# Loading a CIN layer's factor tiles from SBUF instead of DRAM, with a reordered head

## The chip, the cores and the metric

The kernel runs on one core of a Trainium2 chip. The metric is the device time of one launch in microseconds (us), as the median of several runs.

## What is computed

A batch of 1024 rows. Each row has 24 ids, which pick one 16-wide embedding from each of 24 tables. A compressed interaction network of three layers follows, and a small dense tower of 208, 512, 256 and 1 columns. In short:

```python
e = stack([tbl_f[ids[:, f]] for f in range(24)], axis=1)          # [1024, 24, 16]
Xk = X0 = e
for W in (W0, W1, W2):                                            # each 64 outputs
    Xk = einsum('bfd,bhd,fho->bod', X0, Xk, W.reshape(24, H_prev, 64))
    outs.append(Xk.sum(axis=2))
h = concatenate([*outs, dense_ctx], axis=1)
h = relu(h @ W_top1 + b_top1); h = relu(h @ W_top2 + b_top2); y = h @ W_top3
```

## The kernel before

The batch is cut into 8 blocks of 128 rows and each block into two units of 64 rows; a unit has 1024 columns (`NT`: 64 rows by 16 embedding elements), held as two halves p of 512.

**Embeddings.** GpSimd gathers rows of the large tables with indirect DMAs into `emb`. For the first two blocks the twelve small tables are not gathered: TensorE spreads the ids (`turn_ids`), DVE compares them to make a one-hot matrix (`find_rows`), TensorE multiplies that with the table held in SBUF (`read_rows`), and DVE picks the right row out of it (`pick_rows`, a product and a reduction). An embedding is split into three bf16 parts (high, mid, low) by ScalarE and DVE in turn (`split_high`, `split_rest`, `split_mid`, `split_low`), and TensorE turns the parts (`turn_xp`) into `xp`, with fields on the partitions.

**Layer 1.** It is symmetric in its two factors. `fill(u, s)` forms with 0/1 columns the sums of all pairs of fields in PSUM, for three groups s of 100 pairs; ScalarE squares them (`square`), and `sum_up(u, s)` contracts the squares with the weights `w0` into `x1`. `copy_x1` puts x1 into the SBUF tile `x1s`, with half p on the partitions 64p to 64p+63.

**Layer 2.** It has 64 x 24 factor pairs. They are formed by DVE as products of 12 pairs of tiles of 128 partitions by 1024 columns: a tile `ta` i (4 per unit) holds 16 rows of x1, each on 8 partitions, and a tile `tb` j (3 per unit) holds 8 fields of x0 repeated 16 times. `multiply(u, i)` makes the products of one i (a group g, six instructions of 512 columns), and `contract(u, q)` multiplies product q = 3i + j with weights `w1` into x2. The products have two buffers of one group each, so DVE can be two groups ahead of TensorE. To spread rows over partitions, ScalarE stores x0 and x1 to DRAM (`store_x0`, `store_x1`), and SP loads them back with a repeating access pattern (lines 324 and 342), 512 KB a tile: in order tb of unit u, then ta of unit u. Each load waits for the store's semaphore, and for the products of the tile that it overwrites (`multiplied`). Unit 0's ta tiles are not loaded: TensorE spreads them into PSUM (`spread_a0`). Unit 0's tb tiles are loaded.

**Layer 3 and the tower.** They use Gram matrices of x2 and x0 (`turn_x0`, `turn_x2`, `build_bd`, `grams`), then `layer3`, `top1`, `top2`, `top3`.

**Order.** Each engine's order is written out by hand. The head (everything up to the first product of unit 0) is one list per engine. After it, TensorE's order goes by the number of the contraction `at` = 12u + q: dictionaries say after which contraction a fill, a sum, a turning or a Gram matrix comes. DVE's order goes by group g with the same dictionaries. For example `turn_xp(2)` comes after contraction 26, and DVE does `reduce_z1(3)`, `reduce_z2(1)` and `split_rest(2)` ahead of group 9 and `split_low(2)` ahead of group 10. `reduce_z2(u)` waits for ScalarE's copy of x2, and so for the unit's last contraction.

In the head TensorE also runs matmuls without a use (`keep_warm`), whose number is given by `WARM`.

Of the kernel before, what the change touches and what calls it, by code (L numbers as in the profile page):

```python
# [23 lines left out]
NU = 2 * NBLK  # L24
# [9 lines left out]
NS = 3  # L34
# [61 lines left out]
WARM = {"split": 6, "xp": 4, "x1": 2}  # L96


def cin_tower(nc, t, out):
    with ExitStack() as ctx:  # L100
# [16 lines left out]
        sel = sb("sel", [P, MASK], BF16)  # L117
        parts = sb("parts", [P, 2, D, NPART, F], BF16)
# [62 lines left out]
        xp_shared = sem("xp_shared")  # L181
        filled = sem("filled")
# [5 lines left out]
        x1_stored = [sem(f"x1_stored_{n}") for n in range(2)]  # L188
# [43 lines left out]
        def x1_stores(u):  # L232
            return 32 * (u // 2 + u % 2)

# [41 lines left out]
        HEAD_BANK = [FB, M1, X2B]  # L276
# [21 lines left out]
        def _(sp):  # L298
# [29 lines left out]
            sp.wait_ge(x0_copied, 1)  # L328
            sp.dma_start(t["x0d"][0, :, :], x0c[:, :]).then_inc(x0_stored[0], 16)
            for u in range(NU):  # L330
                sp.wait_ge(x0_stored[u % 2], 16 * (u // 2) + 16)
# [4 lines left out]
                if u == 0:  # L336
                    continue
# [28 lines left out]
        def _(act):  # L366
# [30 lines left out]
            def square(u, s, bank=FB):  # L397
                act.wait_ge(filled, fills(u, s))
# [4 lines left out]
            def copy_x0(u):  # L403
                act.wait_ge(filled, fills(u, 0))
                act.wait_ge(x0_stored[(u - 1) % 2], 16 * ((u - 1) // 2) + 16)
                nc.scalar.activation(x0c[:, :].rearrange("f (p n) -> f p n", p=2), ps[0:F, FB:FB + 2, :],  # L406
                                     ACT.Copy).then_inc(x0_copied, 1)

            def store_x0(u):
                act.wait_ge(x0_copied, u + 1)  # L410
                nc.scalar.dma_start(t["x0d"][u, :, :], x0c[:, :]).then_inc(x0_stored[u % 2], 16)

            def store_x1(u):
                act.wait_ge(x1_copied, u + 1)
                for p in range(2):
                    nc.scalar.dma_start(t["x1d"][u, :, NH * p:NH * p + NH], x1s[H * p:H * p + H, u % 2, :]
                                        ).then_inc(x1_stored[u % 2], 16)

            def copy_x1(u):
                act.wait_ge(summed, fills(u, NS - 1))  # L420
                if u > 2:
                    act.wait_ge(x1_stored[u % 2], x1_stores(u - 2))
# [721 lines left out]
```

## Time and profile before

| | us |
|---|---|
| median of 3 runs | 392.43 (392.32 to 393.2) |
| the profiled execution | 390.31 |
| its span in the profile | 388.50 |
| TensorE busy in it | 361.8 (93%) |
| DVE busy | 290.1 (75%) |
| ScalarE busy | 169.2 (44%) |

The profile shows one execution. Its span is the time from the first to the last instruction; the difference to the execution's own time lies around it. Times in the views count from the span's start. PE is TensorE, DVE is VectorE, ACT is ScalarE, POOL is GpSimd, SP is SyncE; an engine's name with a q is its queue of DMA issues. In a row of the order of time, the first number is the start, the second the time taken, then the line of the kernel, the operation, what it writes and reads, and the count; the bracket gives the engine's idle time before it and what ended that. TensorE's durations overlap, so that a group is read by its start and its end. PEclk is the granted clock of TensorE, where 1.00 is 2.4 GHz and 0.50 is 1.2 GHz.

### The profile page before, as it was taken

To read this page: it belongs to the slowest core of one execution; us is meant where nothing else is said; L and a number is where in the kernel's file an instruction comes from. 1 tells how busy PE (TensorE), PEld (TensorE's weight loads), DVE (VectorE), ACT (ScalarE), POOL (GpSimd) and SP (SyncE) were. 2 spreads that over 40 slices of the span, in tenths; PEclk is the share of its full clock that TensorE was granted. 3 is DMA by queue.
4 is the path that set the end of the run, shared out by engine and by line. 5 is a ranking of instruction groups with operands and counts; after the bars stand their busy time and mean duration, and the time that the engine had idled before them with its cause. 6 is when DMAs were issued, how large, how long until landed. Compare 5 with 4: busy or idle time off the path is not lost.

```text
span 388.5 us, 6877 instructions
## 1 busy us (share of the span) xinstructions
PE 361.8 (93%) x2668; PEld 154.3 (40%) x2668; DVE 290.1 (75%) x480; ACT 169.2 (44%) x267; POOL 184.9 (48%) x174
## 2 busy tenths in 40 slices
PE   2787999986999999999999999999999999997986
PEld 2573232323333353453333443443333533543445
DVE  3737799769689756959899586769899469586851
ACT  1125346532655544535464445355546435123222
POOL 5777777777779788777777795000000000000000
PEclk9969999996999999999999999999999999999999
DMA  5944877899889898979889796786897977890000
GB/s 121 150 95 100 184 167 191 206 234 254 203 205 219 207 230 188 246 184 226 186 177 252 173 238 169 174 196 160 210 237 191 237 186 176 189 218 2 3 0 2
DMA packets 32757, 67.88 MB, mean 175 GB/s; under 512 B 11145, under 2 KB 16133, under 8 KB 32725
## 3 DMA queue, kind: packets, MB, share of 16 engines
q1 hardware_dynamic: 23694, 60.23, 65.6%
q10 hardware_dynamic: 3590, 5.81, 5.1%
q0 software_dynamic: 5440, 1.40, 3.6%
q8 instruction: 21, 0.34, 0.4%
q14 instruction: 12, 0.09, 0.1%
HBM read 61.91 MB, written 5.51 MB: 174 GB/s over the span
## 4 chain that ended last, share of the span: by engine, by line
PE 75%; DVE 13%; DMA 5%; issue 3%; ACT 3%; ACTq 0%; DVEq 0%
PE ps L823 37%; DVE prod L629 9%; PE ps L812 8%; PE ps L802 6%; PE ps L891 4%; PE ps L901 4%; PE ps L877 3%; PE ps L851 3%; PE ps L787 2%; PE ps L767 2%; DMA ta<-in_tbl_dram 2%; PE ps L842 2%; DMA ta<-x1d 1%; DMA x1d<-x1s 1%; PE ps L776 1%
## 5 line engine op out<-in xcount | busy, mean ns | idle before, releaser
L629 DVE TENSOR_TENSOR prod<-ta,tb 128x512 f32<-128x512 f32 x360 | 222.7, 688 | 9.7 <-DMA ta<-x1d 8.6
L361 POOL DMA_INDIRECT emb<-in_tbl_dram,ids_sb x170 | 184.7, 1087 | 54.0 <-issue 51.5
L823 PE MATMUL ps<-prod,w 128*64 128x512 f32 x768 | 197.1, 609 | 0.3 <-DVE prod L629 0.3
L823 PEld LDWEIGHTS ps<-prod,w 128*64 128x64 f32 x768 | 46.4, 136 | 79.2 <-issue 51.0
L401 ACT ACTIVATE sq<-ps 100x1024 f32<-100x1024 f32 x48 | 48.9, 1023 | 35.5 <-PE ps L802 34.2
L812 PE MATMUL ps<-sq,w 100*64 100x512 f32 x192 | 50.4, 600 | 1.8 <-ACT sq L401 1.8
L642 DVE TENSOR_REDUCE z2h<-ps 128x32 f32<-128x512 f32 x16 | 11.0, 688 | 26.7 <-ACT x L431 26.7
L802 PE MATMUL ps<-xp,sel 72*100 72x512 bf16 x96 | 30.0, 398 | 1.0 <-ACT xp L395 0.5
L395 ACT ACTIVATE xp<-ps 72x1024 bf16<-72x1024 bf16 x15 | 14.5, 1014 | 22.3 <-PE ps L787 20.2
L802 PEld LDWEIGHTS ps<-xp,sel 72*100 72x100 bf16 x96 | 8.2, 123 | 38.4 <-issue 34.1
L812 PEld LDWEIGHTS ps<-sq,w 100*64 100x64 f32 x192 | 13.0, 137 | 23.4 <-issue 21.9
L438 ACT ACTIVATE bd<-ps,consts 128x384 f32<-128x384 f32 x32 | 17.3, 579 | 9.4 <-issue 6.6
L635 DVE TENSOR_REDUCE z1h<-ps 128x32 f32<-128x512 f32 x16 | 10.9, 682 | 12.4 <-ACT x1s L425 12.3
L425 ACT ACTIVATE x1s<-ps 128x512 f32<-128x512 f32 x16 | 9.6, 597 | 24.4 <-PE ps L812 24.2
L456 ACT ACTIVATE gram<-ps 128x384 f32<-128x384 f32 x30 | 13.1, 488 | 15.7 <-PE ps L851 15.3
L648 DVE TENSOR_TENSOR zb<-ps,z3b 64x256 f32<-64x256 f32 (+1 forms) x5 | 1.8, 362 | 21.3 <-ACT z3b L470 21.3
L851 PEld LDWEIGHTS ps<-bd,x2t 64*64 64x64 f32 x512 | 11.4, 134 | 13.7 <-issue 12.9
L629 DVE TENSOR_TENSOR prod<-ps,tb 128x512 f32<-128x512 f32 x24 | 14.8, 676 | 2.7 <-DMA tb<-x0d 2.0
L431 ACT ACTIVATE x<-ps 128x512 f32<-128x512 f32 x16 | 9.5, 596 | 14.3 <-PE ps L823 14.3
L787 PE MATMUL ps<-sel,parts 128*72 128x128 bf16 x128 | 9.5, 232 | 6.2 <-DVE parts L611 6.2
L406 ACT ACTIVATE x0c<-ps 24x1024 f32<-24x1024 f32 x15 | 15.0, 1001 | 0.0
L851 PE MATMUL ps<-bd,x2t 64*64 64x96 f32 x512 | 14.4, 250 | 0.6 <-ACT x2t L562 0.6
(80 smaller groups left out, 252.9 us busy)
## 6 DMA issues: line engine op xcount, KB each, us to landing
ta<-x1d SPq DMA_DIRECT2D x60, 512.0 KB, 8.6
tb<-x0d SPq DMA_DIRECT2D x48, 512.0 KB, 7.9
x1d<-x1s ACTq DMA_DIRECT2D x30, 128.0 KB
emb<-in_tbl_dram,ids_sb POOLq DMA_INDIRECT x170, 3.7
x0d<-x0c ACTq DMA_DIRECT2D x15, 96.0 KB
w<-in_W_slots_dram SPq DMA_DIRECT2D x2, 384.0 KB, 8.0
wt<-in_W_top_dram SPq DMA_DIRECT2D x1, 512.0 KB, 10.4
ta<-in_tbl_dram ACTq DMA_DIRECT2D x5, 78.1 KB
```

Source lines behind the costliest of these rows:

```text
L361: pool.indirect_dma_start(emb[:, k % NEMB, f, :], None, t[f"tbl_{SLOTS[f]}"], bass.IndirectOffsetOnAxis(ap=ids_sb[:, F * k + f:F * k + f + ...
L401: nc.scalar.activation(sq[:, s, :, :], sums(bank), ACT.Square).then_inc(squared, 1)
L406: nc.scalar.activation(x0c[:, :].rearrange("f (p n) -> f p n", p=2), ps[0:F, FB:FB + 2, :], ACT.Copy).then_inc(x0_copied, 1)
L438: ins = nc.scalar.activation(bd[:, :, j, :], ps[:, M0, 0:4 * NP * F].rearrange("r (a f) -> r a f", f=F), ACT.Copy, scale=mask[:, j:j + 1])
L629: nc.vector.tensor_tensor(prod[:, g % 2, j, cols], a0(i)[:, p, :] if u == 0 else ta[:, u % 2, i, cols], tb[:, u % 3, j, cols], ALU.mult).t ...
L787: ins = nc.tensor.transpose(ps[0:FR, FB + 2 * d // D, :].bitcast(BF16)[:, at:at + P], parts[:, k % 2, d, :, :].rearrange("s n f -> s (n f) ...
L802: ins = nc.tensor.matmul(ps[0:LR, bank + p, :], sel[0:FR, SEL + LR * s:SEL + LR * s + LR], half(k, u, p), start=True, stop=True)
L812: ins = nc.tensor.matmul(ps[H * p:H * p + H, X1B, :], w0[:, s, :], sq[:, s, p, :], start=s == 0, stop=s == NS - 1)
L823: ins = nc.tensor.matmul(ps[H * p:H * p + H, X2B + u % 2, :], w1[:, q, :], prod[:, g % 2, j, NH * p:NH * p + NH], start=q == 0, stop=q == ...
L851: ins = nc.tensor.matmul(ps[H * p:H * p + H, M1 + e, n * g:n * g + n], x2t[r, u % 2, g, H * p:H * p + H], bd[r, a, :, :].rearrange("r j f ...
L891: ins = nc.tensor.matmul(ps[:, M1 + m % 2, 0:n * P], w[:, cols], x[:, k0 * P:(k0 + n) * P], start=part == 0, stop=part == 1)
L901: ins = nc.tensor.matmul(ps[:, M1 + m, 0:n * P], wt2[:, c, P * m:P * m + P], h1[:, c, 0:n * P], start=c == 0, stop=c == TOP1 // P - 1)
```

## The change

**x1 tiles.** `store_x1`, the DRAM tensor `x1d` and its semaphores are gone. SP loads each ta tile out of `x1s` as soon as `x1_copied` says that x1 is there, in two DMAs, one for each half p. A tile i now holds the x1 rows i, i+4, i+8 and so on, and no longer 16 rows in sequence; `spreads` and `tile_rows` order the constants and weights to fit. `copy_x1(u)` waits for the loads of unit u-2 that read the same buffer.

**Unit 0's tb tiles.** They are no longer stored and loaded. `selb` is a 0/1 matrix made by DVE in three casts; `spread_b0(j)` makes tile j in PSUM with two matmuls, and one copy by DVE (j = 0) or by ScalarE (j = 1, 2) takes it to SBUF. DVE's copy and SP's store of unit 0's x0 are gone.

**The head's order.** `turn_ids(1, c)` and `read_rows(1, 0)` of the second block come earlier on TensorE, among them around the transposes of the dense input; w0's small product comes after them. There are nine instead of six warming matmuls ahead of `turn_xp(0)`. The fills come in the order 1, 2, 0 and the sums in the same order, each as soon as its own square is done. On DVE `pick_rows` is cut into `mark_rows` (the product) and `pick_rows` (the reduction), and `find_rows(1, c)` is spread among the split steps.

```diff
-WARM = {"split": 6, "xp": 4, "x1": 2}
+WARM = {"split": 9, "xp": 4, "x1": 2}
...
+        selb = sb("selb", [FR, NJ, HU, FU], BF16)
...
-        HEAD_BANK = [FB, M1, X2B]
+        HEAD_BANK = [M1, M1, X2B]
+        HEAD_ORDER = [1, 2, 0]
+        B0_BANK = [FB, FB, X2B]
...
-            sp.wait_ge(x0_copied, 1)
-            sp.dma_start(t["x0d"][0, :, :], x0c[:, :]).then_inc(x0_stored[0], 16)
-            for u in range(NU):
-                sp.wait_ge(x0_stored[u % 2], 16 * (u // 2) + 16)
+            for u in range(1, NU):
+                sp.wait_ge(x0_stored[u % 2], x0_stores(u))
...
-                sp.wait_ge(x1_stored[u % 2], x1_stores(u))
+                sp.wait_ge(x1_copied, u + 1)
                 for i in range(NI):
                     if u > 1:
                         sp.wait_ge(multiplied, products(u - 2, NJ * i + NJ - 1))
-                    sp.dma_start(ta[:, u % 2, i, :],
-                                 t["x1d"][u, HU * i:HU * i + HU, :].unsqueeze(1).to_broadcast([HU, FU, NT])
-                                 ).then_inc(a_loaded[u % 2][i], 16)
+                    for p in range(2):
+                        sp.dma_start(ta[:, u % 2, i, NH * p:NH * p + NH],
+                                     x1s[H * p + i:H * p + H:NI, u % 2, :].unsqueeze(1).to_broadcast([HU, FU, NH])
+                                     ).then_inc(a_loaded[u % 2][i], 16)
...
+            def copy_b0(j):
+                act.wait_ge(b0_filled, j + 1)
+                nc.scalar.activation(tb[:, 0, j, :].rearrange("r (p n) -> r p n", p=2),
+                                     ps[:, B0_BANK[j]:B0_BANK[j] + 2, :], ACT.Copy).then_inc(b0_copied, 1)
...
-            def store_x1(u):
-                act.wait_ge(x1_copied, u + 1)
-                for p in range(2):
-                    nc.scalar.dma_start(t["x1d"][u, :, NH * p:NH * p + NH], x1s[H * p:H * p + H, u % 2, :]
-                                        ).then_inc(x1_stored[u % 2], 16)
...
-            square(0, 1, HEAD_BANK[1])
-            square(0, 2, HEAD_BANK[2])
-            act.wait_ge(x0_copied, 1)
-            square(0, 0, HEAD_BANK[0])
+            for s in HEAD_ORDER:
+                square(0, s, HEAD_BANK[s])
+            copy_b0(1)
             copy_x1(0)
+            copy_b0(2)
             square(1, 0)
...
+            find_rows(1, 0)
             split_rest(0, slice(LOOK, F))
+            find_rows(1, 1)
...
-            for c in range(LOOKED[1]):
-                find_rows(1, c)
+            find_rows(1, 2)
+            split_rest(0, slice(0, LOOK))
             dve.wait_ge(w0_single, 1)
-            nc.vector.tensor_copy(w0[0:F, 0, :], ps[0:F, X1B, 0:H]).then_inc(w0_ready, 1)
-            split_rest(0, slice(0, LOOK))
+            nc.vector.tensor_copy(w0[0:F, 0, :], ps[0:F, X2B, 0:H]).then_inc(w0_ready, 1)
             split_low(0, slice(0, LOOK))
+            mark_rows(1, 0)
             dve.wait_ge(xp_turned, 1)
             nc.vector.tensor_copy(*turned_half(0, 1)).then_inc(xp_shared, 1)
+            mark_rows(1, 1)
+            dve.wait_ge(b0_filled, 1)
+            nc.vector.tensor_copy(tb[:, 0, 0, :].rearrange("r (p n) -> r p n", p=2), ps[:, B0_BANK[0]:B0_BANK[0] + 2, :]
+                                  ).then_inc(b0_copied_v, 1)
...
+            def spread_b0(j):
+                for p in range(2):
+                    ins = nc.tensor.matmul(ps[:, B0_BANK[j] + p, :], selb[:, j, :, :].rearrange("r h f -> r (h f)"),
+                                           half(0, 0, p), start=True, stop=True)
+                ins.then_inc(b0_filled, 1)
...
-                pe.wait_ge(squared, fills(u, s) if u > 0 else NS)
+                order = HEAD_ORDER if u == 0 else range(NS)
+                pe.wait_ge(squared, NS * u + order.index(s) + 1)
...
+            turn_ids(1, 0)
+            turn_ids(1, 1)
             pe.wait_ge(consts_loaded, 16)
             pe.wait_ge(dense_loaded, 16)
...
             ins.then_inc(dense_turned, 1)
+            turn_ids(1, 2)
+            read_rows(1, 0)
             pe.wait_ge(w0_halved, 2)
+            pe.wait_ge(picked, LOOKED[0])
...
             ins.then_inc(w0_single, 1)
-            for c in range(LOOKED[1]):
-                turn_ids(1, c)
-            read_rows(1, 0)
-            pe.wait_ge(w0_ready, 1)
             read_rows(1, 1)
             pe.wait_ge(rows_found, lookups(1))
-            pe.wait_ge(picked, LOOKED[0])
-            keep_warm(WARM["split"], X2B)
+            pe.wait_ge(dense_copied, 1)
+            keep_warm(WARM["split"], M1)
             turn_xp(0)
-            pe.wait_ge(dense_copied, 1)
-            keep_warm(WARM["xp"], X2B)
+            keep_warm(WARM["xp"], M1)
+            pe.wait_ge(w0_ready, 1)
             pe.wait_ge(xp_copied, 1)
             pe.wait_ge(xp_shared, 1)
-            for s in range(NS):
-                fill(0, s, HEAD_BANK[s])
+            fill(0, HEAD_ORDER[0], HEAD_BANK[HEAD_ORDER[0]])
+            fill(0, HEAD_ORDER[1], HEAD_BANK[HEAD_ORDER[1]])
+            pe.wait_ge(sel_ready, 1 + NJ)
+            spread_b0(0)
             read_rows(1, 2)
+            pe.wait_ge(squared, 1)
+            fill(0, HEAD_ORDER[2], HEAD_BANK[HEAD_ORDER[2]])
+            pe.wait_ge(b0_copied_v, 1)
+            spread_b0(1)
             pe.wait_ge(picked, lookups(1) - 1)
-            for s in range(NS):
-                sum_up(0, s)
+            sum_up(0, HEAD_ORDER[0])
+            sum_up(0, HEAD_ORDER[1])
+            spread_b0(2)
+            sum_up(0, HEAD_ORDER[2])
+            pe.wait_ge(b0_copied, 1)
             fill(1, 0)
```

## Rows read from the trace of the kernel before

**Rows 1.** The profile page, busy time (share of the span) and DMA busy tenths in 40 slices.

```profile
PE 361.8 (93%) x2668; PEld 154.3 (40%) x2668; DVE 290.1 (75%) x480; ACT 169.2 (44%) x267; POOL 184.9 (48%) x174
...
DMA  5944877899889898979889796786897977890000
```

**Rows 2.** Stretches: us; PE, PEld, DVE, ACT, POOL busy (instructions); PEclk, DMA share, GB/s.

```profile
20.10:27.00 6.90, 6.36 (x33) 5.43 (x34) 2.88 (x6) 1.37 (x3) 5.07 (x7) 0.51 0.63 127
...
30.40:33.80 3.40, 1.80 (x11) 1.26 (x9) 3.37 (x5) 2.81 (x3) 2.61 (x3) 1.00 0.22 36
...
88.40:95.20 6.80, 4.06 (x28) 2.29 (x32) 6.50 (x12) 1.93 (x2) 5.08 (x6) 0.50 1.08 241
...
110.00:170.00 60.00, 59.81 (x450) 24.11 (x449) 48.38 (x79) 30.20 (x48) 49.15 (x36) 1.00 0.92 219
```

**Rows 3.** TensorE in the head, in order of time.

```profile
20.11 0.84 PE L932 MATMUL ps<-w,consts 100*24 100x64 f32 x6 [2.64 <-DVE w L691]
...
27.72 1.06 PE L787 MATMUL ps<-sel,parts 128*72 128x128 bf16 x16
28.61 0.93 PE L916 MATMUL ps<-sel 128*128 128x452 bf16 x4
29.88 1.50 PE L802 MATMUL ps<-xp,sel 72*100 72x512 bf16 x6 [0.35 <-ACT xp L395]
31.22 0.98 PE L767 MATMUL ps<-ta 125*128 125x160 f32 x6
33.98 2.80 PE L812 MATMUL ps<-sq,w 100*64 100x512 f32 x12 [1.78 <-ACT sq L401]
```

**Rows 4.** ScalarE in the head, in order of time.

```profile
21.25 0.53 ACT L380 ACTIVATE parts<-emb 128x192 bf16<-128x192 f32 x1 [0.83 <-DMA emb<-in_tbl_dram,ids_sb]
...
30.99 2.85 ACT L401 ACTIVATE sq<-ps 100x1024 f32<-100x1024 f32 x3 [1.16 <-PE ps L802]
36.81 0.60 ACT L425 ACTIVATE x1s<-ps 128x512 f32<-128x512 f32 x1 [2.98 <-PE ps L812]
```

**Rows 5.** DVE in order of time.

```profile
24.75 0.48 DVE L611 TENSOR_TENSOR parts<-rest,parts 128x192 bf16<-128x192 f32 x1 [0.59 <-ACT parts L386]
...
38.83 1.29 DVE L629 TENSOR_TENSOR prod<-ps,tb 128x512 f32<-128x512 f32 x2 [0.69 <-PE ps L776]
...
59.10 3.78 DVE L629 TENSOR_TENSOR prod<-ta,tb 128x512 f32<-128x512 f32 x6 [1.64 <-DMA ta<-x1d]
...
80.97 3.79 DVE L629 TENSOR_TENSOR prod<-ta,tb 128x512 f32<-128x512 f32 x6 [5.75 <-DMA ta<-x1d]
...
90.31 0.78 DVE L611 TENSOR_TENSOR parts<-rest,parts 128x384 bf16<-128x384 f32 x1
```

**Rows 6.** The chain that ended last, near 71 us.

```profile
70.98 4.86 DMA x1d<-x1s
```

**Rows 7.** SyncE's DMA issues in order of time, near 76 us.

```profile
75.86 3.50 SPq L342 DMA_DIRECT2D ta<-x1d  x4
```

**Rows 8.** TensorE in order of time, 81 to 95 us.

```profile
81.81 2.83 PE L823 MATMUL ps<-prod,w 128*64 128x512 f32 x8 [0.29 <-DVE prod L629]
...
85.17 1.08 PE L823 MATMUL ps<-prod,w 128*64 128x512 f32 x4
91.14 1.92 PE L787 MATMUL ps<-sel,parts 128*72 128x128 bf16 x16 [4.89 <-DVE parts L611]
92.99 1.97 PE L823 MATMUL ps<-prod,w 128*64 128x512 f32 x4
```

**Rows 9.** Costliest groups of instructions: busy, mean ns, idle before and releaser.

```profile
L642 DVE TENSOR_REDUCE z2h<-ps 128x32 f32<-128x512 f32 x16 | 11.0, 688 | 26.7 <-ACT x L431 26.7
...
L629 DVE TENSOR_TENSOR prod<-ps,tb 128x512 f32<-128x512 f32 x24 | 14.8, 676 | 2.7 <-DMA tb<-x0d 2.0
```

**Rows 10.** DMA queues: packets, MB, share of 16 engines' span.

```profile
q1 hardware_dynamic: 23694, 60.23, 65.6%
q10 hardware_dynamic: 3590, 5.81, 5.1%
```

More of the change, by code:

```diff
@@ L181, in cin_tower @@
         xp_shared = sem("xp_shared")
+        b0_filled = sem("b0_filled")
+        b0_copied = sem("b0_copied")
+        b0_copied_v = sem("b0_copied_v")
         filled = sem("filled")
@@ L229, in fills, with x0_stores, a_loads, b_loads @@
             return NS * u + s + 1
-        def x1_stores(u):
+        def x0_stores(u):
+            return 16 * (u // 2 + u % 2)
+        def a_loads(u):
             return 32 * (u // 2 + u % 2)
+        def b_loads(u):
+            return 16 * (u // 3 + (u % 3 > 0))
         def half(k, u, p):
@@ L397, in square @@
             def square(u, s, bank=FB):
-                act.wait_ge(filled, fills(u, s))
+                act.wait_ge(filled, fills(u, s) if u > 0 else HEAD_ORDER.index(s) + 1)
                 if u > 0:
@@ L421, in copy_x1 @@
                 if u > 2:
-                    act.wait_ge(x1_stored[u % 2], x1_stores(u - 2))
+                    for i in range(NI):
+                        act.wait_ge(a_loaded[u % 2][i], a_loads(u - 2))
                 if u == 2:
@@ L597, in pick_rows @@
                 ).then_inc(picked, 1)
+            def pick_rows(k, c):
+                n = sum(LOOKED[:k]) + c
+                slots, w = CHUNKS[c]
+                cols = D * w * len(slots)
                 dve.wait_ge(picked, n + 1)
@@ L622, in multiply @@
                 for j in range(NJ):
-                    if i == 0:
-                        dve.wait_ge(b_loaded[u % 3][j], 16 * (u // 3 + 1))
+                    if i == 0 and u > 0:
+                        dve.wait_ge(b_loaded[u % 3][j], b_loads(u))
+                    elif i == 0 and j > 0:
+                        dve.wait_ge(b0_copied, j)
+                    elif i == 0:
+                        dve.wait_ge(b0_copied_v, 1)
                     if g > 1:
@@ L681, in _ @@
             find_rows(0, 0)
+            find_rows(0, 1)
+            for j in range(NJ):
+                nc.vector.tensor_copy(selb[:, j, :, :],
+                                      consts[0:FR, SELT + FU * j:SELT + FU * j + FU].unsqueeze(1).to_broadcast([FR, HU, FU])
+                                      ).then_inc(sel_ready, 1)
             for c in range(NCHUNK):
-                if c + 1 < NCHUNK:
+                if 0 < c < NCHUNK - 1:
                     find_rows(0, c + 1)
+                mark_rows(0, c)
                 pick_rows(0, c)
+            find_rows(1, 0)
             split_rest(0, slice(LOOK, F))
+            find_rows(1, 1)
             dve.wait_ge(w0_loaded, N_W0)
@@ L691, in _ @@
             nc.vector.tensor_scalar(w0[:, :, :], w0[:, :, :], 0.5, None, ALU.mult).then_inc(w0_halved, 1)
[L692 to L693 removed]
+            find_rows(1, 2)
+            split_rest(0, slice(0, LOOK))
             dve.wait_ge(w0_single, 1)
[L695 to L696 removed]
+            nc.vector.tensor_copy(w0[0:F, 0, :], ps[0:F, X2B, 0:H]).then_inc(w0_ready, 1)
             split_low(0, slice(0, LOOK))
+            mark_rows(1, 0)
             dve.wait_ge(xp_turned, 1)
             nc.vector.tensor_copy(*turned_half(0, 1)).then_inc(xp_shared, 1)
+            mark_rows(1, 1)
+            dve.wait_ge(b0_filled, 1)
+            nc.vector.tensor_copy(tb[:, 0, 0, :].rearrange("r (p n) -> r p n", p=2), ps[:, B0_BANK[0]:B0_BANK[0] + 2, :]
+                                  ).then_inc(b0_copied_v, 1)
             pick_rows(1, 0)
[L701 to L705 removed]
+            pick_rows(1, 1)
+            mark_rows(1, 2)
+            pick_rows(1, 2)
             reduce_z1(0)
@@ L812, in sum_up @@
                     ins = nc.tensor.matmul(ps[H * p:H * p + H, X1B, :], w0[:, s, :], sq[:, s, p, :],
-                                           start=s == 0, stop=s == NS - 1)
+                                           start=s == order[0], stop=s == order[-1])
                 ins.then_inc(summed, 1)
```

30 lines of the change are left out of this document (12 added, 18 removed).

## The prediction

> **What bounds the kernel now.** I read the busy shares first [rows 1]: TensorE is busy 93% of the span, DVE 75%, ScalarE 44%. So the time is TensorE's work plus the places where it stands still. The stretches show where these are: from 110 us on it is busy 59.81 of 60 us at the full clock, 1.00 [rows 2], and only two places before that are bad. One is the head, with a granted clock of 0.51 from 20.1 to 27.0 us, and 1.60 us without a matmul in 30.4 to 33.8. The other is 88.4 to 95.2 us, at half clock (the 1.2 GHz level) and 4.06 of 6.8 us busy.
>
> The order of time of TensorE and DVE says why. Before 20.11 TensorE is idle 2.64 us, waiting for DVE's w0 [rows 3]; the half clock starts there. Near 80 us it is a chain. The x1 of unit 2 is stored to DRAM (4.86 us, and only then does SP issue its load) [rows 6, 7]; DVE has been idle 5.75 us when the first tile lands at 80.97, and so DVE is late with everything up to the low part of block 2 at 90.31 [rows 5]. TensorE stands 4.89 us before turn_xp(2) at 91.14, and the clock has fallen, so that 16 transposes take 1.92 us where they took 1.06 in the head [rows 3, 8]. These two places are all that the change can win on TensorE; later waits for loads don't reach it.
>
> **The head, up to the first fill.** I call T the start of fill(0): 29.88 now [rows 3]. Three things bound the new T.
>
> Data: ScalarE gets block 0's gathers at 21.25 [rows 4]. From there it is split_high 0.53, split_rest about 0.47, split_mid 0.53, split_low 0.48 [rows 4, 5]: the low part can be ready at 23.3. It is ready at 25.23 now, because DVE had three find_rows and the wait for w0_single queued ahead of its part of it. The new order puts them where DVE waited for ScalarE.
>
> TensorE: the seven id turnings, the dense transposes and read_rows(1,0) now lie in the 2.64 us gap before 20.11. What is left comes after w0_halved (20.1 now; two find_rows are new ahead of it on DVE, and DVE's waits for ScalarE take up part of them: I take 20.5): w0_single, 0.5 to 0.84; read_rows(1,1), 0.98 at full clock [rows 3]; nine warming matmuls at 0.93/4 = 0.23 each, 2.1; the turning, 1.06. That gives 20.5 + 0.6 + 1.0 + 2.1 + 1.1 = 25.3. With the copy of xp (T starts 1.10 after the turning's end now) T is 26.4. If nothing waits but the data, 23.3 + 1.1 + 1.1 = 25.5 is the least. If the clock stays low, everything costs double: 20.5 + 0.84 + 2.0 + 4.2 + 1.92 + 1.1 = 30.5, no gain at all. I take 26.4, because the gap that came before the half clock is filled. **Gain 3.5, bounds -0.6 and 4.4.**
>
> **From T to the first product.** Added on TensorE: three spread_b0 of two matmuls. Six such took 1.50 [rows 3], so about 0.5 each, 1.5 in sum. Removed: the wait of 1.78 before the sums, which now start with the first two pairs' squares instead of all three. Step by step from T: two fills 1.1, spread_b0(0) to 1.6, read_rows(1,2) to 2.6, fill 3.1, spread_b0(1) 3.7 (b0's first copy on DVE, some 1.2, has ended by 2.9), two sums of 0.9 to 5.5, spread_b0(2) 6.1, last sum 7.0. The x1 copy then starts at T + 7.05; now it starts at 36.81, T + 6.93 [rows 4]. ScalarE's queue holds three squares (0.95 each), copy_b0(1), the x1 copy and copy_b0(2): the last ends at about T + 8.7, and spread_a0(1), which waits for it, comes after spread_a0(0), at T + 9. The first product starts at 38.83, T + 8.95, now [rows 5]. So this part is **worth nothing, -0.1**; its cover is the wait for the squares, and without it the 1.5 would be on the path. Three casts of selb on DVE fall into its wait for the table loads.
>
> What the tiles do buy is what follows: products of unit 0 wait 2.0 us in two pieces for the tb loads [rows 9]; these are gone. TensorE shows no idle time for it, but it ran at DVE's pace. Between nothing and 2.0 I take **1.0**.
>
> **x1 straight from SBUF.** Removed per unit: two stores from ScalarE's queue and their landing. Added: four more DMAs on SP; four issues took 3.50 us, so SP needs up to 7.0 us per unit, where it now mostly waits, and the first tile is complete two issues after the copy. Behind them on SP are only later loads and, once, the top weights. For unit 2 the first tile would land at 80.97 - 4.86 (store) - 0.5 (its issue) + 0.9 (second issue) = 76.5, and by the two gains so far at 72.0. DVE's six products of it (3.78 [rows 5]) end at about 76. In unit 1 the wait of 1.64 us before 59.10 goes too.
>
> What is late next: DVE does reduce_z2(1) ahead of its next six products, and that needs the end of unit 1's contraction, 81.5 now [rows 8], 77.0 then. From there: x2 copy 0.60, z2 0.69 [rows 9], six products 3.77, split_low 0.78, and some 0.8 for queueing on ScalarE and hand-overs: turn_xp(2) starts at 83.6 in place of 91.14, a **gain of 7.5 in all**, head included. TensorE now needs from 81.81 to 86.25 for what lies ahead of it, of which about 1.0 is waiting for products [rows 8]; it would be there at 77.0 + 3.4 = 80.4, so it still waits about 3.2 us. Will the clock fall again? After 1.78 us of idle it stayed full [rows 2, 3], after 2.64 and 4.89 it was half. If it stays, turning and the next product group come back from 1.92 + 1.97 to 1.06 + 1.08 [rows 3, 8]: 1.75. I take half of it, **0.9** (bounds 0 and 1.75). Past 95 us TensorE is the bound and DVE keeps up, so the gain is kept, and no term grows with the number of units.
>
> Sum: 3.5 - 0.1 + 1.0 + 3.1 (7.5 less the head's 4.4) + 0.9 = 8.4. The profiled execution took 390.31 (span 388.50 and 1.8 around it) and would take 381.9; the median of the runs is 392.43, so I say **384.0**.
>
> **Do the DMA engines stand it?** They are busy 0.92 from 110 to 170 us [rows 2] and from 59 to 350 about 0.86 by the slices' digits [rows 1], so some 40 us are free. The 60 ta tiles are 31.5 MB; queue 1 takes 0.656 x 388.5 / 60.23 = 4.2 us per MB [rows 10], so 133 us. The stores leave: 3.9 MB at queue 10's 0.051 x 388.5 / 5.81 = 3.4 us per MB, 13 us. Thus the new tiles may cost 1.40 times the old before the engines are the bound, and about 1.46 before the gain is eaten. They go in pieces of 2 KB in place of 4 KB. Lower bound: queue 10's rate, nearly the same 2 KB rows out of x1s, 0.81 times. Upper: a piece of 2 KB costs what one of 4 KB does, 2.0 times. I take 0.8 to 1.2, near the row with the same source.
> Each half of x1s lies on 64 partitions. The trace first: queue 10, whose stores read just these halves, moved a MB in 3.4 us of its packets' own time, 293 GB/s [rows 10]. The Trainium skill ("SBUF — State Buffer", Door 1: the DMA port swizzle) speaks against it: partitions 0 to 63 reach only 8 of 16 ports, 196 GB/s measured and about 218 at best. By that page, called an estimate, a tile of 0.524 MB takes 2.4 to 2.7 us instead of 2.2, 1.09 to 1.2 times; the row shows no such limit, though its packets seldom ran alone, and even the page's price stays under 1.40, so neither moves the time.
>
> **Rivals.**
> A, the head gains little: clock half again, or nine warming matmuls longer than what they cover. For: they cost 0.6 more than six, and all reads ran at half clock so far. Against: the gap is filled. T about 29, gain 8.4 - 2.6 = 5.8 and without the clock's 0.9 about 5: **387**.
> B, the stall at turn_xp(2) vanishes altogether or the head reaches its 25.5: 8.4 + 0.9 + 0.9, or with the whole 2.0 of the tb waits 11: **381.5**.
> C, slower: loads from SBUF make the DMA engines the bound, first where gathers run beside them (110 to 170 us), and DVE waits for ta in each unit. Decides from 1.46 times on. At 1.5: 66 - 13 - 40 = 13 us added, less 8.4, **397**; at 2.0 over 460. For: eight reads of one partition, no such transfer in the trace. Against: the row of queue 10.
> D, a factor near 1.43 eats just the gain: about 392.
>
> **Chances.** Forecast 0.54 (its own range 382 to 386), A 0.20, B 0.11, C 0.12, D 0.03. A measurement of this kernel tells about 0.2% from no change. Faster 0.85, same 0.02, slower 0.13. The range leaves out C, D and the far end of B: 381.0 to 389.0.
>
> **What would show it.** In the new profile: fill(0) at 26 to 27 and the first product near 35.5; clock 1.00 from 17 us on; no DVE wait for tb in unit 0; first ta tile of unit 2 some 1 us of issue plus 5 us after its x1 copy; turn_xp(2) near 84 after a wait of 2 to 4 us; queue 1 with 2 KB pieces and a share not over 0.75. T still near 29, or a clock of 0.5 after 20 us, is A. A DMA share near 1.00 with DVE waiting for ta past 110 us is C, and makes the prediction wrong.

## The result and the profile after

After takes **379.97 us** (median of 4 runs, 378.9 to 380.44); before took 392.38 us in the same measurement (390.92 to 393.2). The ratio is 0.9684, with a 95% interval of 0.9648 to 0.972. On a second chip it was 0.9716 (0.9666 to 0.9766): 379.56 against 391.08. The prediction said 384.0 in a range of 381.0 to 389.0. The direction was right, and both places that it named did gain. But the kernel also gained at a third place that it did not name, and it gained more than the range allowed.

The two profiled executions took 390.31 and 380.44, a difference of 9.87; the medians differ by 12.4. So before's profiled execution was a quick one. This has to be kept in mind below, where the profiles' difference is taken apart.

The page's busy times of after, in a span of 378.6 us, answer to [rows 1]:

```profile
PE 360.2 (95%) x2677; PEld 152.1 (40%) x2677; DVE 290.8 (77%) x483; ACT 171.2 (45%) x269; POOL 178.7 (47%) x174
```

Four stretches of after (us; busy us of PE, PEld, DVE, ACT, POOL; PEclk, DMA share, GB/s) answer to [rows 2]:

```profile
20.10:27.00 6.90, 6.49 (x48) 4.17 (x49) 3.41 (x7) 3.11 (x5) 5.31 (x6) 1.00 0.61 126
27.00:33.80 6.80, 6.73 (x33) 2.37 (x31) 5.24 (x6) 4.46 (x6) 5.04 (x6) 1.00 0.08 7
82.00:88.90 6.90, 6.24 (x56) 3.54 (x56) 5.59 (x9) 2.79 (x4) 5.38 (x6) 0.51 1.03 239
...
100.00:170.00 70.00, 69.71 (x508) 28.13 (x505) 54.04 (x88) 35.49 (x55) 54.75 (x51) 1.00 0.90 218
```

The head is at the full clock, where it was at 0.51, and TensorE is busy 6.49 of its 6.9 us. But near 82 us the clock is again 0.51 for 6.9 us, just as before at 88.4.

TensorE of after in order of time answers to [rows 3, 8]:

```profile
21.49 1.88 PE L954 MATMUL ps<-sel 128*128 128x452 bf16 x9
23.31 1.08 PE L818 MATMUL ps<-sel,parts 128*72 128x128 bf16 x16
...
25.55 1.04 PE L833 MATMUL ps<-xp,sel 72*100 72x512 bf16 x4 [0.39 <-ACT xp L405]
...
28.88 1.94 PE L850 MATMUL ps<-sq,w 100*64 100x512 f32 x8
...
35.26 1.58 PE L861 MATMUL ps<-prod,w 128*64 128x512 f32 x4
...
78.71 1.08 PE L861 MATMUL ps<-prod,w 128*64 128x512 f32 x4
82.66 1.92 PE L818 MATMUL ps<-sel,parts 128*72 128x128 bf16 x16 [2.87 <-DVE parts L628]
84.51 1.98 PE L861 MATMUL ps<-prod,w 128*64 128x512 f32 x4
```

The first fill is at 25.55 (was 29.88) and the first contraction at 35.26 (was 39.67). The wait of 1.78 before the sums is gone. turn_xp(2) starts at 82.66 (was 91.14) after a wait of 2.87 (was 4.89), and takes 1.92 us, as in before.

DVE of after answers to [rows 5]:

```profile
22.78 0.48 DVE L628 TENSOR_TENSOR parts<-rest,parts 128x192 bf16<-128x192 f32 x1 [0.48 <-ACT parts L396]
...
34.42 7.27 DVE L650 TENSOR_TENSOR prod<-ps,tb 128x512 f32<-128x512 f32 x12 [0.69 <-PE ps L807]
...
51.05 3.84 DVE L650 TENSOR_TENSOR prod<-ta,tb 128x512 f32<-128x512 f32 x6
...
70.00 2.54 DVE L650 TENSOR_TENSOR prod<-ta,tb 128x512 f32<-128x512 f32 x4 [0.17 <-DMA ta<-x1s]
...
76.17 0.83 DVE L622 TENSOR_TENSOR rest<-emb,parts 128x384 f32<-128x384 f32 x1 [1.72 <-ACT parts L390]
76.90 0.68 DVE L656 TENSOR_REDUCE z1h<-ps 128x32 f32<-128x512 f32 x1
77.50 0.68 DVE L663 TENSOR_REDUCE z2h<-ps 128x32 f32<-128x512 f32 x1
78.09 3.80 DVE L650 TENSOR_TENSOR prod<-ta,tb 128x512 f32<-128x512 f32 x6
81.82 0.78 DVE L628 TENSOR_TENSOR parts<-rest,parts 128x384 bf16<-128x384 f32 x1
```

The low part in the head is ready at 23.26, the first product is at 34.42, and the products of unit 0 run through (7.27 us for twelve, with no wait for tb). Unit 1 starts at 51.05 without a wait, unit 2 at 70.00 with one of 0.17 us, where it was 5.75.

SP's issues of unit 2's ta tiles answer to [rows 7], and the queues, with the landing time of a half tile, to [rows 10]:

```profile
65.44 6.87 SPq L352 DMA_DIRECT2D ta<-x1s  x8
```

```profile
q1 hardware_dynamic: 31866, 58.56, 62.4%
...
q10 hardware_dynamic: 1190, 1.88, 1.8%
...
ta<-x1s SPq DMA_DIRECT2D x120, 256.0 KB, 4.6
```

Eight issues take 6.87 us. They start at 65.44, when the x1 copy has ended (64.83 + 0.59), and not 4.9 us of store later. A half tile lands in 4.6 us. Queue 1's share fell from 65.6% to 62.4%.

One more place differs, and it stands in no row ahead of the prediction: layer3 of the last batch but one. In before TensorE stops 2.10 us in the middle of its 96 matmuls:

```profile
348.56 1.39 PE L877 MATMUL ps<-gram,w 64*64 64x64 f32 x78
352.04 0.56 PE L877 MATMUL ps<-gram,w 64*64 64x64 f32 x18 [2.10 <-issue]
```

In after they run through in 1.63 us:

```profile
341.07 1.63 PE L915 MATMUL ps<-gram,w 64*64 64x64 f32 x96
342.63 2.80 PE L861 MATMUL ps<-prod,w 128*64 128x512 f32 x12
```

The contractions give a scale that both kernels share. Each number is the start in before less the start in after, from the rows shown: first contraction 39.67 - 35.26 = 4.41; after turn_xp(2) 92.99 - 84.51 = 8.48; then it shrinks, since after's half clock covers more of the work behind, to 348.56 - 341.07 = 7.49 at the start of layer3; behind layer3 it is 352.53 - 342.63 = 9.90, and so for the whole spans, 388.5 - 378.6 = 9.9. From there on nothing differs.

### The profile page after: what moved, and what is told of

The parts are those of the page before. It is cut to its first block, busy times and chain, and to the rows that moved or that the text cites. A ratio compares the mean times of both kernels' runs of the same rounds, so it can differ in the third digit from the quotient of the medians.

```text
span 378.6 us, 6945 instructions
## 1 busy us (share of the span) xinstructions
PE 360.2 (95%) x2677; PEld 152.1 (40%) x2677; DVE 290.8 (77%) x483; ACT 171.2 (45%) x269; POOL 178.7 (47%) x174
## 3 DMA queue, kind: packets, MB, share of 16 engines
q1 hardware_dynamic: 31866, 58.56, 62.4%
q10 hardware_dynamic: 1190, 1.88, 1.8%
## 4 chain that ended last, share of the span: by engine, by line
PE 82%; DVE 10%; issue 2%; DMA 2%; ACT 2%; ACTq 0%; DVEq 0%
PE ps L861 41%; PE ps L850 10%; DVE prod L650 7%; PE ps L833 6%; PE ps L929 4%; PE ps L939 4%; PE ps L889 3%; PE ps L915 3%; PE ps L818 2%; PE ps L880 2%; DMA ta<-in_tbl_dram 2%; PE ps L798 1%; PE ps L807 1%; PE ps L947 1%; PE ps L869 1%
## 5 line engine op out<-in xcount | busy, mean ns | idle before, releaser
L371 POOL DMA_INDIRECT emb<-in_tbl_dram,ids_sb x170 | 178.5, 1050 | 54.1 <-issue 51.5
L467 ACT ACTIVATE gram<-ps 128x384 f32<-128x384 f32 x30 | 13.1, 488 | 16.1 <-PE ps L889 15.7
L488 ACT ACTIVATE h<-ps,bt 128x256 f32<-128x256 f32 (+1 forms) x16 | 7.2, 448 | 21.3 <-PE ps L929 21.3
L650 DVE TENSOR_TENSOR prod<-ps,tb 128x512 f32<-128x512 f32 x24 | 14.6, 678 | 0.7 <-PE ps L807 0.7
## 6 DMA issues: line engine op xcount, KB each, us to landing
w<-in_W_slots_dram SPq DMA_DIRECT2D x2, 384.0 KB, 8.1
w<-in_W_tiles_dram SPq DMA_DIRECT2D x1, 384.0 KB, 9.1
```

The costliest lines, as they stand in the source:

```text
L371: pool.indirect_dma_start(emb[:, k % NEMB, f, :], None, t[f"tbl_{SLOTS[f]}"], bass.IndirectOffsetOnAxis(ap=ids_sb[:, F * k + f:F * k + f + ...
L650: nc.vector.tensor_tensor(prod[:, g % 2, j, cols], a0(i)[:, p, :] if u == 0 else ta[:, u % 2, i, cols], tb[:, u % 3, j, cols], ALU.mult).t ...
```

## The experiments

### The two parts alone

The kernel of before with only the tile loads changed:

```diff
-                sp.wait_ge(x1_stored[u % 2], x1_stores(u))
+                sp.wait_ge(x1_copied, u + 1)
...
-                    sp.dma_start(ta[:, u % 2, i, :],
-                                 t["x1d"][u, HU * i:HU * i + HU, :].unsqueeze(1).to_broadcast([HU, FU, NT])
+                    for p in range(2):
+                        sp.dma_start(ta[:, u % 2, i, NH * p:NH * p + NH],
+                                     x1s[H * p + i:H * p + H:NI, u % 2, :].unsqueeze(1).to_broadcast([HU, FU, NH])
...
```

> The head of before, with x1's tiles loaded straight from SBUF. Theory 1 (the prediction's sum, with the sizes of the changed kernel's trace): the two parts add. The tiles alone bring turn_xp(2) from 91.1 us to about 91.1 - 3.4 = 87.7, TensorE still waits about 3 us before it and the clock still falls to half after that, so the gain is 3.4 less some 1.0: 2 to 3 us, about 390 if the median of before is 392.4. Theory 2 (the tiles carry more than the head, for example because stores and loads through DRAM also hold up other work later): a gain of 6 us or more. In the profile: no wait of DVE for ta in units 1 and 2; the tb waits of unit 0 (2.0 us) are still there.

Measured: 384.12 us (382.96 to 386.11), ratio 0.9835 (0.9776 to 0.9895), 7.0 us less than before's 391.08. Theory 1's 2 to 3 us was wrong by a factor of two and more, and theory 2's 6 us or more is met. TensorE in order of time, at turn_xp(2) and at layer3:

```profile
87.62 1.80 PE L781 MATMUL ps<-sel,parts 128*72 128x128 bf16 x16 [2.86 <-DVE parts L605]
89.35 1.97 PE L817 MATMUL ps<-prod,w 128*64 128x512 f32 x4
...
344.72 1.63 PE L871 MATMUL ps<-gram,w 64*64 64x64 f32 x96
```

turn_xp(2) is at 87.62, as theory 1 worked out (87.7), and the clock falls. What theory 1 lacked is at the end: layer3's 96 matmuls run through. On the scale of the contractions this kernel is 3.8 us ahead of before's first profile when layer3 starts, and 6.3 us when it has ended. Its head also shows something of before's: it is at half clock for 3.4 us and not 6.8, and the first fill comes at 29.39 instead of 29.88, yet the first contraction is no earlier (39.59 against 39.67), because DVE's first product waits 1.12 us for a tb tile. So those loads were a second bound of the old head, beside the clock.

The kernel of after with x1 stored to DRAM and loaded back:

```diff
-                sp.wait_ge(x1_copied, u + 1)
+                sp.wait_ge(x1_stored[u % 2], x1_stores(u))
...
                         copy_x1(v)
+                        store_x1(v)
```

> The head of after (order, spread_b0, nine warming matmuls), with x1's tiles stored to DRAM and loaded back as before. Theory 1: the first fill starts near 25.6 and everything up to the wait for unit 2's tiles comes 5 us earlier; that wait is again over 5 us, TensorE again stands about 4.9 us before turn_xp(2) and the clock falls, so the gain is that of the head, 5 us: about 387. Theory 2: the head's gain is lost in the wait for loads, since the loads don't come earlier: gain under 2 us. Theory 3: the head gives more than it shows, 8 us or more.

Measured: 386.59 us (385.03 to 389.72), ratio 0.9881 (0.9842 to 0.992), 4.5 us less than before: theory 1, which said 5. The same places of its profile:

```profile
86.72 1.92 PE L827 MATMUL ps<-sel,parts 128*72 128x128 bf16 x16 [4.92 <-DVE parts L637]
...
344.39 1.26 PE L924 MATMUL ps<-gram,w 64*64 64x64 f32 x67
348.01 0.68 PE L924 MATMUL ps<-gram,w 64*64 64x64 f32 x29 [2.36 <-issue]
```

It comes to turn_xp(2) at 86.72, 4.4 us ahead of before, with the same wait (4.92) and the same slow turning. And it stops 2.36 us in layer3. The parts add: 7.0 + 4.5 = 11.5 us, and both together gave 391.08 - 379.56 = 11.5 on that chip. Each interval is about 2 us wide on either side, so the agreement to a tenth is luck. The sum of the spans' differences says the same more roughly: 6.3 + 3.9 = 10.2 against 9.9.

### Both kernels again

> The changed kernel once more, beside the others on one chip. Theory 1: a ratio of 0.968 as measured before, of which the profiles' pair (390.31 and 380.44) explains 9.9 us; the other 2.5 us must be something that most executions of before have and its profiled one lacks. Theory 2: the 2.5 us are scatter of the runs, and the ratio is near 0.975 here. In the profile: turn_xp(2) near 82.7 with half clock behind it, no standstill of 2 us in layer3 near the end.

> The kernel of before, unchanged, for a second profile and for the scatter. In its first profile TensorE stands 2.10 us in the middle of layer3 at 349.95 us with nothing that it waits for, and the after profile has no such place: that is 2.4 us of the difference of the two profiles. Theory 1: it is part of each execution of before, and it shows again at the same place. Theory 2: it comes and goes at chance; then it is missing here or lies elsewhere, and the span is nearer to 386 or has other such places. Median expected 392.4 either way, ratio 1.00.

Measured: after 379.56 us (379.17 to 380.66), ratio 0.9716, between the two theories; before 391.1 us (388.76 to 394.78, 10 runs), ratio 0.9999 (0.996 to 1.0038). After's second profile again has a wait of 2.86 us before turn_xp(2) and no stop in layer3. Before's second profile, with a span of 388.9, has the stop again, but shorter (0.96 us); it waits 4.92 us before turn_xp(2). So the stop belongs to the kernel and its length varies. The second pair of profiles (390.71 and 379.72) differs by 11.0 us, although its stop is worth only 1.3: the sizes of the single terms vary from execution to execution, as the table near the end shows.

Before also scatters more: its runs lie between 388.5 and 395 us with mean granted clocks of 0.969 to 0.991, after's between 378.9 and 380.7 with 0.991 or 0.995. Part of the scatter goes with the clock (388.51 us at 0.987, 393.4 and 393.7 at 0.978), part does not: at 0.982 it took anything from 389.26 to 391.63.

### What stops TensorE in layer3

Queue 8 of the profile fetches instructions, 16 KB each; that they are TensorE's is inferred, from what follows. The queues of before in two stretches that follow on each other, up to 349.2 us and behind it:

```profile
q1 hardware_dynamic: 542, 2.02, 103.9%
...
q8 instruction: 1, 0.02, 4.6%
q1 hardware_dynamic: 17, 0.00, 2.1%
```

And of after, up to 337.1 us and behind it:

```profile
q1 hardware_dynamic: 496, 0.91, 104.8%
...
q8 instruction: 1, 0.02, 5.2%
q1 hardware_dynamic: 15, 0.01, 2.0%
```

In both the engines are full with the last unit's tiles, and the fetch comes within 0.3 us of their end. In before that is at 349.3 us, 8.3 us after contraction 168, when TensorE has already started layer3; it stops at 349.95. In after it is at 337.2, 3.7 us after contraction 168, before layer3 starts at 341.07. The tiles end earlier because they start earlier: SP issues them 1.8 us before contraction 168 in before and 5.8 us before it in after, where no store of x1 comes first. The next experiment puts load behind it on purpose:

```diff
+            sp.wait_ge(multiplied, products(NU - 3, NC - 1))
+            for j in range(NJ):
+                sp.dma_start(tb[:, NU % 3, j, :],
+                             t["x0d"][NU - 1, FU * j:FU * j + FU, :].unsqueeze(0).to_broadcast([HU, FU, NT])
+                             ).then_inc(end_loaded, 16)
...
+            sp.wait_ge(end_loaded, 16 * NJ)
```

> After, with three more tile loads (1.5 MB out of DRAM, nothing reads them) behind the last unit's ta tiles. Theory 1: the standstill of TensorE in layer3 near the end (2.10, 0.96 and 2.36 us in three profiles with x1 through DRAM, none in three with x1 from SBUF) is a fetch of TensorE's instructions (queue 8, 16 KB) that starts only when the large tiles queued ahead of it have landed: in all six profiles it starts within 1 us of the last large packet's end, 7.2 to 8.7 us after contraction 168 with DRAM, 3.7 to 4.0 with SBUF. Then the added 1.5 MB put it off by some 5 us, and TensorE stands 1 to 6 us in or ahead of layer3: 381 to 385. Theory 2: the fetch does not wait for tiles, and the standstill has to do with x1's stores or its place in the program: no standstill, 379.6.

Measured: 381.11 us (380.54 to 382.5), ratio 0.9726 (0.9657 to 0.9796), 1.1 to 1.6 us over after's two medians. This kernel and all that follow ran on another chip, where before took 391.8 and after itself was not run, so a difference of 1 us from after is not sure by the times alone; the traces decide. Its TensorE near layer3:

```profile
338.15 1.26 PE L922 MATMUL ps<-gram,w 64*64 64x64 f32 x67
342.04 0.69 PE L922 MATMUL ps<-gram,w 64*64 64x64 f32 x29 [2.63 <-issue]
```

The stop is back, 2.63 us, in the same place, and the fetch comes 8.8 us after contraction 168 in place of 3.7. That is theory 1. One detail of it is not borne out: the fetch started at 339.3, while the added tiles went on until 342.1. So it does not wait for the queue to be empty; that it waits for what was queued ahead of it fits, but is inferred.

The packets of all the profiles allow a closer check. In the five with a stop, TensorE goes on 1.3 to 1.5 us after the fetch has landed, whatever the stop's length. And the length follows the fetch. The fifth is the kernel with two extra tiles, described below, whose fetch comes 6.4 us after contraction 168; layer3 there is:

```profile
340.03 1.26 PE L927 MATMUL ps<-gram,w 64*64 64x64 f32 x67
341.48 0.69 PE L927 MATMUL ps<-gram,w 64*64 64x64 f32 x29 [0.19 <-issue]
```

| kernel | fetch after contraction 168, us | stop, us |
|---|---|---|
| after (twice), tiles only, turn 25, turn 24, no warming | 3.7 to 4.0 | none |
| rows in sequence | 5.6 | none |
| two extra tiles | 6.4 | 0.19 |
| before, second profile | 7.2 | 0.96 |
| before, first profile | 8.3 | 2.10 |
| head only | 8.7 | 2.36 |
| load at end | 8.8 | 2.63 |

Every stop is the fetch's delay less 6.2 to 6.3 us, with and without x1 in DRAM. That leaves nothing to x1's stores as such or to the place in the program (theory 2).

In this run the wait of 2.86 us before turn_xp(2) was there, but the clock held (columns as above):

```profile
82.00:88.90 6.90, 6.19 (x80) 3.06 (x82) 6.90 (x12) 3.52 (x6) 5.38 (x6) 1.00 1.05 260
```

So this wait of 2.9 us may or may not cost the clock. In after's first profile it fell for 6.8 us; in its second, in the tiles-only kernel and in three below (rows in sequence, two extra tiles, no warming) for 3.4; here not at all. From the start of turn_xp(2) to contraction 36 it took 17.4 us with the long fall, 16.1 to 16.2 with the short one, and 14.6 without one. So the fall costs 1.6 or 2.8 us when it comes. For this reason the stop does not show in the profiled time: this execution was 2.9 us ahead of after's first when layer3 started, and level with it behind.

### The wait before turn_xp(2)

```diff
-TURN_AT = {1: 6, 2: 26}
+TURN_AT = {1: 6, 2: 25}
```

> After, with turn_xp(2) after contraction 25 instead of 26, so that block 2's rest and low parts are made on DVE before reduce_z1(3), reduce_z2(1) and group 9, not behind them. Theory 1 (the wait of 2.87 us before turn_xp(2) is DVE's chain z2, six products, split_low, and the half clock behind it follows from that wait): the wait falls to under 0.8 us, the clock stays at 1.00, gain 2.9 + 0.5 to 1.0 less what waits next: 376 to 377. Theory 2: the DVE is behind anyway in units 1 and 2, another wait of the same size comes a few contractions later: 379 to 380.

Measured: **376.03 us** (375.68 to 376.44), ratio 0.9583 (0.9517 to 0.9649): by the medians 3.5 us faster than after's 379.56, by the ratios (0.9583 against 0.9684 and 0.9716) 1.0 to 1.4%, and the fastest version of this study. TensorE at the same place:

```profile
78.63 0.66 PE L880 MATMUL ps<-consts,x 128*128 128x128 f32 x4
79.12 1.06 PE L818 MATMUL ps<-sel,parts 128*72 128x128 bf16 x16
80.11 1.94 PE L861 MATMUL ps<-prod,w 128*64 128x512 f32 x8
```

No wait, and 16 transposes in 1.06 us at the full clock. That is theory 1: with the tiles there in time, the order on DVE, which put z1, z2 and six products ahead of split_low, was what held up turn_xp(2), and no wait of the same size came in its place. The 3.5 us hold both the wait and the half clock that followed it. One contraction earlier still:

> After, with turn_xp(2) after contraction 24. With 25 the wait before it fell from 2.87 to under 0.6 us and the time to 376.03. Theory 1: the split of block 2 now needs its high part before contraction 20's squares have cleared ScalarE, and DVE takes split_rest ahead of group 8, whose tile is there already: products of group 8 come 1 to 2 us later, TensorE waits for them or for the parts some 0.5 to 1.5 us: 376.5 to 377.5. Theory 2: the last 0.6 us of waiting go as well: 375.5.

Measured: 376.2 us (375.99 to 377.25), ratio 0.9595 (0.9521 to 0.967). The wait is 0.82 us and contraction 25 comes 1.9 us later than with 25. That is theory 1's mechanism, and there is no gain over 25, though the time is a little under its 376.5 to 377.5. In the profiles this order is 1.3 us behind that of 25 at contraction 191, the last one, and level with it at the end: the profiled execution of 25 has half clock for 3.4 us in the last layer3, which this one lacks.

### Do the DMA engines stand it

The tile of 16 x1 rows in sequence, with the constants and weights of before for it:

```diff
-                                     x1s[H * p + i:H * p + H:NI, u % 2, :].unsqueeze(1).to_broadcast([HU, FU, NH])
+                                     x1s[H * p + HU * i:H * p + HU * i + HU, u % 2, :].unsqueeze(1).to_broadcast([HU, FU, NH])
```

> After, with each ta tile from 16 x1 rows in sequence (16 neighbouring partitions of x1s) instead of every fourth. Theory 1 (what the two kernels' 2 KB packets show, 124 ns each, is the DMA engine's own rate and the side written): no change, 379.6, tiles land in 4.6 us. Theory 2 (the Trainium skill, SBUF - State Buffer, the DMA port swizzle: 16 neighbouring partitions reach 4 ports, some 109 GB/s at best; every fourth of 64 reaches 8): called an estimate, a tile of 0.524 MB takes 4.8 us instead of 2.0; four per unit are 19 of a unit's 21 us, the DMA engines become the bound, DVE waits for ta in each unit, 20 us or more slower, over 400.

Measured: 378.51 us (377.56 to 379.14), ratio 0.964 (0.9572 to 0.9708), the same as after or a little faster. DVE's waits for ta from 40 to 340 us, and the landing time of a half tile:

```profile
DVE prod L650 <- DMA ta<-x1s: 6.6, 3, 2.8
...
ta<-x1s SPq DMA_DIRECT2D x120, 256.0 KB, 6.0
```

The source does matter: a half tile lands in 6.0 us and not 4.6, and DVE waits 6.6 us for ta in all, where after waits 0.2. None of it reaches TensorE. The packets of 2 KB themselves took 157 ns on average and not 124, so 2.5 us a tile and not 2.0. The Trainium skill ("SBUF — State Buffer", Door 1) gives the direction. Its size does not hold here: the estimate from its ports was 4.8 us a tile and over 400 for the kernel, and the runs show 2.5 and 378.5.

Two more tile loads for each unit, into a buffer that nothing reads:

```diff
+                    if i < 2:
+                        k = 2 * (u - 1) + i
+                        for p in range(2):
+                            if k > 0:
+                                sp.wait_ge(spare_loaded[p], 16 * k)
+                            sp.dma_start(spare[:, p, :],
+                                         x1s[H * p + i:H * p + H:NI, u % 2, 0:448].unsqueeze(1).to_broadcast([HU, FU, 448])
+                                         ).then_inc(spare_loaded[p], 16)
```

> After, with two more tile loads per unit out of x1s (half tiles of 448 columns, 0.46 MB a pair, into a spare buffer that nothing reads): 44% more ta traffic. The prediction's rival C said that the DMA engines become the bound when ta tiles cost 1.40 times those of before. Theory 1: queue 1's 2 KB packets took 31% of 16 engines' span in after, 44% more are 14%, which fits in the idle share except beside the gathers: DMA share near 1.00 from 100 to 170 us, first waits of DVE for ta there, 380 to 384. Theory 2: still nothing, 379.6, the margin is larger than computed. Theory 3: over 390.

One run, 381.42 us, a span of 379.6 against 377.9 and 378.6. Stretch of 100 to 170 us, columns as above:

```profile
100.00:170.00 70.00, 69.59 (x508) 28.14 (x504) 54.84 (x89) 35.68 (x54) 54.61 (x51) 1.00 0.99 253
```

The engines are at a share of 0.99 (after: 0.90), and TensorE is still busy 69.59 of 70 us. DVE waits once for ta, 2.8 us. The margin that the prediction worked out against its rival C is there. Nor are the 1 to 2 us of this one run the loads' price: at contraction 191, the last one, it is at 364.78, where after's two profiles are at 365.31 and 364.60, and of the 0.18 over the second its stop of 0.19 is all. It loses them behind that, where no tile is loaded. After's first profile there, then this one:

```profile
369.97 1.63 PE L915 MATMUL ps<-gram,w 64*64 64x64 f32 x96 [0.82 <-ACT gram L576]
...
369.43 2.69 PE L927 MATMUL ps<-gram,w 64*64 64x64 f32 x96 [0.82 <-ACT gram L588]
```

The clock is at half from 369.7 for 3.4 us. From contraction 191 to the end it takes 14.8 us, and in after 13.3. The waits before it are the same in both (0.70, 0.57 and 0.82 us in after), so this fall too comes in some executions and not in others. It is also in the profile of the turning after contraction 25, and in none of the other ten.

### The nine warming matmuls

```diff
-WARM = {"split": 9, "xp": 4, "x1": 2}
+WARM = {"split": 0, "xp": 4, "x1": 2}
```

> After, without the nine warming matmuls ahead of turn_xp(0). In after they run from 21.49 to 23.37 and the low part of the split is ready at 23.26. Theory 1 (the reordering fills the gap, the data bound T, and the nine matmuls only lie in DVE's and ScalarE's shadow): the turning starts at 23.3 as before, the clock stays at 1.00, time 379.6 as after. Theory 2 (they hold the clock): the clock falls to half within the turning, xp, fills and spreads take longer, T and the first product come 1 to 3 us later, 381 to 383.

Measured: 381.33 us (379.44 to 382.98), ratio 0.9733 (0.9652 to 0.9814). TensorE of the profiled run, 379.44 us:

```profile
20.48 1.08 PE L798 MATMUL ps<-ta 125*128 125x160 f32 x6
23.53 1.05 PE L818 MATMUL ps<-sel,parts 128*72 128x128 bf16 x16 [1.97 <-DVE parts L628]
```

In this execution theory 1 holds: TensorE waits 1.97 us for the low part, the turning starts at 23.53 as in after (23.31), and the clock stays. But its four runs are 379.44 at a mean clock of 0.994, 380.23 at 0.990, 382.43 at 0.986 and 382.98 at 0.982, and after's eight runs were never under 0.991. So in two of four executions the clock was at half for longer than in any of after's, and the two took 382.4 and 383.0, as theory 2 says. But the mean clock does not say where it fell: no profile caught it in this head, and two profiles of other kernels show a fall in the last layer3. That the nine matmuls guard the head is therefore argued and not shown, and with four runs the difference of 1.4 to 1.8 us from after's medians is not sure either.

## Why the prediction was wrong

Its range ended at 381.0, 1.0 us over the measured time. The forecast of 384.0 was 4.0 too high, and this has two parts: the sum was 1.5 short of the profiles' pair (8.4 against 9.9), and the step from the profiled execution to the median was wrong by about 2.6. Either part alone would have left the time in the range: 392.4 - 9.9 is 382.5, and 379.97 + 1.5 is 381.5.

The terms in us follow from the starts of TensorE's work, before less after. The second pair is the two kernels profiled again:

| term | forecast | first pair | second pair |
|---|---|---|---|
| the head to the first fill | 3.5 | 4.3 | 3.3 |
| from T to the first contraction | -0.1 | 0.1 | 0.5 |
| the tb waits, to the third contraction | 1.0 | 0.6 | 0.5 |
| the tiles, to the contraction behind turn_xp(2) | 3.1 | 3.5 | 5.1 |
| the clock behind it, to layer3 | 0.9 | -1.0 | 0.3 |
| layer3 of the last batch but one | 0 | 2.4 | 1.3 |
| sum | 8.4 | 9.9 | 11.0 |

By its own steps, with the sizes of the first pair:

- **The head to the first fill**: 3.5 expected, 4.33 measured (29.88 - 25.55). The new T is the data bound: split_low ends at 23.26 where 23.3 was worked out, and the nine matmuls end with it, at 23.37. The sum for TensorE's queue was 0.9 too long, since w0's product started at 20.12 and not 20.5 and the warming took 1.88. In after's second profile the low part came later, TensorE waited 0.57 us for it, and T was 26.24, so the data bound it there too.
- **From T to the first product**: -0.1 expected; 8.87 us in place of 8.95, +0.1. In the second pair before's first product waited 1.15 us for tb, a bound that this step did not have.
- **The tb waits**: 1.0 expected, 0.6 measured between the first and the third contraction.
- **The tiles up to turn_xp(2)**: 83.6 expected for its start, 82.66 measured; the wait 3.2 against 2.87. Unit 2's first products came at 70.00 (72.0 expected), and the tile no longer set the time, as the step said. The chain went over one more piece than the step named: DVE waited 1.72 us for ScalarE's split_high(2), then did split_rest, z1 and z2 ahead of the six products.
- **The clock behind it**: +0.9 expected. In the profile it fell again, and by contraction 36 had cost 1.0. This step failed in sign for that pair. The experiments show three outcomes at the same wait, so its size is a matter of chance.
- **"later waits for loads don't reach it"**: this step failed in kind. The prediction took all waits for DMA beyond 95 us as hidden, because it looked only at waits for tiles, and so put what comes later at nothing. The row of the stop in layer3 (2.10 us, released by nothing) was in the trace of before and was not used. It is a wait for a DMA too, that of TensorE's instructions, which lay behind the last ta tiles. The tiles from SBUF are there earlier and free it: +2.4.
- **From the profile to the median**: the sum was taken off before's profiled execution (390.31 to 381.9), and then before's distance from there to its median, 2.1, was added whole for 384.0. It does not carry over: after's profiled execution took 380.44, which is 0.5 above its median. Before's executions scatter over 6 us and after's over 2, and the change takes away much of what makes them long. Where before's longer executions lose these us is open: both its profiles are of shorter ones (390.31 and 390.71). They differ in the length of the stop in layer3 and of DVE's waits for ta (8.6 and 11.9 us in all), and these are candidates, no more.

Of the rivals, A (the head gains little) is refuted by the head-only kernel. C is refuted by after itself, whose 2 KB packets cost less than the old ones at a DMA share of 0.90, and two kernels with costlier or more loads did not reach it either. B (381.5) was the nearest. Of its conditions, the head's 25.5 came true in the first profile and not in the second, the stall did not vanish, and the rest of the gain came from terms that it does not have; that its time lies near the measured one is luck.

The prediction's estimate from the Trainium skill ("SBUF — State Buffer", Door 1) was 1.09 to 1.2 times the old cost for a tile. Measured, the 2 KB packets of after took 124 ns and the 4 KB packets of before 273, so 3.8 and 4.2 us per MB, 0.91 times. The row of queue 10 was the better guide. Rival D's factor of 1.43 does not fit the prediction's own sum, by which the gain is eaten at 1.46; nothing else hangs on it.

## What to carry to other kernels

A gap in TensorE's order "released by nothing" may be its instruction fetch standing behind large DMAs; read the queue of instruction fetches beside it, above all where many short matmuls follow a burst of loads. Here TensorE went on 1.3 to 1.5 us after the fetch had landed, and that is the sign to look for. Work out a gain against the typical execution and not only the profiled one: when the profiled time is well off the median, the missing part is something that the change may remove too. After a long wait has been shortened, what now sets it is often one step in the written order: here moving a turning by one contraction gave 3.5 us, nearly as much as the whole head (4.5).

## What was not expected of the hardware

An instruction fetch (16 KB, queue 8) that came 6.4 to 8.8 us after contraction 168 stopped TensorE for 0.19 to 2.63 us, in five profiles; one that came 3.7 to 5.6 us after it did not, in seven. One wait of 2.9 us at one place left the clock full in one execution, and half for 3.4 or 6.8 us in others. Three waits of 0.6 to 0.8 us near the end came with half clock for 3.4 us in two profiles of twelve. Loads out of 16 neighbouring partitions of SBUF landed in 6.0 us and out of every fourth in 4.6 us.
